# Straight programs over 32 graphs in place of a hardware loop over four steps

### What does this kernel compute?

```python
x = _layernorm(x + _L0_gnn_ref(x, adj, ...))   # attention: adj * exp(q k^T), row-normalised, times v
x = _layernorm(x + _L1_gnn_ref(x, adj, ...))   # adj * exp(leaky_relu(si + sj)), 3 hops, one weight each
x = _layernorm(x + _L2_gnn_ref(x, adj, ...))   # hypergraph conv on (adj != 0), hidden 512, norm, conv again
x = _layernorm(x + _L3_gnn_ref(x, adj, ...))   # mean of neighbours by adj, concat with x, linear, relu
```

### What does the change do?

`walk` no longer makes a loop: all turns are written out, `B + lags - 1` of them, and every wait value is a constant. The parts of the program and their order are the same, on each of the four engines. The loop registers go.

```diff
-def walk(eng, B, tick, lags, load_lags=()):
-    def peeled(k):
+def walk(B, tick, lags):
+    for k in range(B + lags - 1):
         def run(op, lag):
             m = k - lag
             if 0 <= m < B:
                 op(m % G, lambda ago=0: m + 1 - ago, lambda ago=0: 16 * (m + 1 - ago))
         tick(run, k)
 
-    first = lags - 1
-    last = first + (B - first) // G * G
-    for k in range(first):
-        peeled(k)
-    with eng.Fori(first, last, G) as i:
-        count = {o: eng.snap(i + (o + 1)) for o in range(-first - 1, G)}
-        loads = {q - lag: None for q in range(G) for lag in load_lags}
-        loads = {o: eng.snap(i * 16 + 16 * (o + 1)) for o in loads}
-        for q in range(G):
-            def run(op, lag):
-                o = q - lag
-                op((first + o) % G, lambda ago=0: count[o - ago], lambda ago=0: loads[o - ago])
-            tick(run, None)
-    for k in range(last, B + lags - 1):
-        peeled(k)
 
 def freed(eng, done, count):
-    if not isinstance(count, int) or count > 0:
+    if count > 0:
         eng.wait_ge(done, count)
...
-            walk(pool, B, tick, 5, load_lags=(0, 1))
+            walk(B, tick, 5)
...
-            walk(act, B, tick, 6, load_lags=(0, 3, 6))
+            walk(B, tick, 6)
...
-            walk(dve, B, tick, 5, load_lags=(0,))
+            walk(B, tick, 5)
...
-            walk(pe, B, tick, 4)
+            walk(B, tick, 4)
```

### Where does the old version spend its time?

The page is one execution under the profiler, slowest core; times in us unless marked ns, Lnnn a source line. Parts: engine busy times, 40 slices in busy tenths (PEclk is TensorE's granted clock), DMA queues, the critical chain, the costliest instruction groups (busy, mean ns, idle before and its releaser), DMA issues.

```text
span 1069.3 us, 22945 instructions
## 1 busy us (share of the span) xinstructions
PE 986.2 (92%) x7996; PEld 971.1 (91%) x7996; DVE 843.1 (79%) x3096; ACT 705.2 (66%) x1382; POOL 684.6 (64%) x713
## 2 busy tenths in 40 slices
PE   6778999989999999989999899989999899999863
PEld 5677999989999999989999899989999899999863
DVE  5658788868888688878888788887888788888743
ACT  3355677756777667757777677767777667777532
POOL 2246777756777577657677667776777667777531
PEclk9899999989999999999999999999999999999987
DMA  7011112112112112212121122121112211110000
GB/s 221 21 41 40 51 51 59 41 42 61 55 56 60 32 41 60 60 51 61 51 58 42 42 60 60 51 61 51 32 49 60 61 54 57 53 57 31 21 20 20
DMA packets 59098, 56.04 MB, mean 52 GB/s; under 512 B 6368, under 2 KB 58592, under 8 KB 58976
## 3 DMA queue, kind: packets, MB, share of 16 engines
q1 hardware_dynamic: 58976, 54.42, 17.4%
HBM read 46.02 MB, written 8.39 MB: 51 GB/s over the span
## 4 chain that ended last, share of the span: by engine, by line
PE 78%; DVE 10%; issue 6%; ACT 2%; POOL 2%; SPq 1%; DMA 0%; DVEq 0%; ACTq 0%; POOLq 0%
PE ps L1019 67%; PE ps L1083 4%; PE ps L1123 2%; PE ps L1026 2%; DVE K L837 2%; PE ps L1080 1%; SPq L266 1%; PE ps L1195 1%; DVE sm L742 1%; DVE Z L935 1%; DVE Z L777 1%; DVE RA L757 1%; PE ps L1117 1%; DVE GB L757 1%; POOL RB L340 0%
## 5 line engine op out<-in xcount | busy, mean ns | idle before, releaser
L1019 PE MATMUL ps<-Y,RB 128*128 128x258 f32 x1152 | 157.9, 286 | 10.3 <-POOL RB L340 5.9
L1019 PEld LDWEIGHTS ps<-Y,RB 128*128 128x128 f32 x1152 | 144.8, 190 | 12.4 <-POOL RB L340 8.4
L1019 PE MATMUL ps<-wk_hi,RA 128*128 128x256 f32 x768 | 150.4, 284 | 6.0 <-DVE Y L757 6.0
L344 POOL TENSOR_TENSOR sm<-sm,minus_half 128x2 f32<-128x2 f32 x128 | 101.6, 794 | 50.7 <-DVE sm L753 50.7
L1019 PEld LDWEIGHTS ps<-wk_hi,RA 128*128 128x128 f32 x768 | 124.1, 190 | 7.7 <-DVE Y L757 7.7
L447 ACT ACTIVATE X<-Z,sm 128x256 f32<-128x256 f32 x192 | 104.7, 597 | 19.4 <-POOL sm L346 19.4
L1019 PE MATMUL ps<-w_hi,RA 128*128 128x256 f32 x512 | 104.5, 287 | 5.5 <-DVE RA L757 5.5
L1019 PE MATMUL ps<-wk_lo,RA 128*128 128x256 f32 x384 | 108.9, 284 | 0.0
L340 POOL TENSOR_TENSOR RB<-E,RB 128x512 fp32r<-128x512 f32 x64 | 82.8, 1293 | 30.9 <-ACT RB L442 30.7
L340 POOL TENSOR_TENSOR RL<-R,RH 128x1024 fp32r<-128x1024 f32 x32 | 76.6, 2395 | 37.3 <-ACT RH L442 37.1
L742 DVE BATCH_NORM_STATS2 sm<-Z 128x6 f32<-128x256 f32 x256 | 95.7, 416 | 2.3
(11 more groups left out here) (180 smaller groups left out, 3194.8 us busy)
## 6 DMA issues: line engine op xcount, KB each, us to landing
A<-in_adjT SPq DMA_DIRECT2D x96, 256.0 KB, 2.8
xT<-in_xT SPq DMA_DIRECT2D x32, 256.0 KB, 2.7
x<-in_x SPq DMA_DIRECT2D x32, 256.0 KB, 2.8
out_x<-O SPq DMA_DIRECT2D x32, 256.0 KB, 2.2
st_w<-in_W2T SPq DMA_DIRECT2D x1, 512.0 KB, 6.3
st_w<-in_W1T SPq DMA_DIRECT2D x1, 512.0 KB, 6.5
st_w<-in_W3T SPq DMA_DIRECT2D x1, 512.0 KB, 6.2
st_bk<-in_bk SPq DMA_DIRECT2D x1, 384.0 KB, 6.1
```

The source lines that it names most:

```text
L344: pool.tensor_tensor(rstd(l, g), veps(l, g), minus_half[:, :], ALU.pow).then_inc(s["rs" + l], 1)
L1019: last = pe.matmul(out, lhs(k, a), rhs(k, b), start=(k == 0 and m == 0), stop=(k == kt - 1 and m == 2))
```

### How long did it take before?

| | before |
|---|---|
| median of 3 runs | 1074.05 us (1070.48 to 1075.38) |
| the profiled execution's own time | 1071.07 us |
| its span | 1069.3 us |
| mean granted TensorE clock | 0.977 |
| TensorE matmul busy | 986.2 us (92%) |
| VectorE busy | 843.1 us (79%) |
| ScalarE busy | 705.2 us (66%) |
| GpSimd busy | 684.6 us (64%) |
| chain that ended last, by engine | PE 78%, DVE 10%, issue 6%, ACT 2%, POOL 2% |

### Faster or slower?

Change in run time: -3.3%.

The kernel after took 1039.33 us (median of 4 runs, 1037.13 to 1039.70); the kernel before, run beside it, 1074.72 us (1070.48 to 1075.49). The ratio is 0.967, with a 95% interval of 0.964 to 0.971: 35.4 us less. The profiled execution took 1039.67 us, with a span of 1037.4 us and a mean granted clock of 0.980.

What follows compares the result with a forecast made beforehand. The prediction took TensorE to bound the kernel, at 29.56 us a steady turn. Removing 35.2 us of back edges from 1074.05 us gave 1038.9 us, with perhaps a microsecond more for loop entry: 1038 us, range 1028 to 1051.

Steps and rivals of the forecast that it cites:

- The bound: Steady loop turn: TensorE is busy for all of 29.56 us, VectorE for 25.59 us; the turn should stay at 29.56 us.
- The main term: 24 turns with six back edges: 744.59 us against 709.4 us for steady turns, so 35.2 us to be removed.
- The main cause: Back edges at the tops of loop bodies: 3.62 us of "issue" on TensorE, 1.75 us on VectorE a turn later.
- Whose edges: TensorE's edge turn took 34.16 us instead of 29.56, the one behind 30.90; no turn made longer by ScalarE or GpSimd alone.
- a smaller stop on VectorE in the turn behind: Top of VectorE's loop body, one turn after TensorE's edge: 1.75 us of "issue", in a turn of 30.90 us.
- prologue and drain: Code before and after the loops: straight already, so claimed to stay as they are.
- the entry into the loops: Start of the loops: perhaps a microsecond more of gain, beyond the 35.2 us.
- The rival that it named: Straight code starving engines: 4.63 us in every second of 28 formerly looped turns adds 65 us, giving 1104 us; slower: chance 0.04.

### Why was the prediction right?

- The bound: it said that TensorE bounds each turn and that a turn without an edge takes 29.56 us in straight code as in the loop. After the change 25 turns took 739.72 us, 29.59 us each, with TensorE busy for all of it at full clock.
- The main term: it put the cost of six back edges, read from turn lengths, at 35.2 us, and forecast 1038.9 us by the sum, 1038 us in the end. The measured time is 1039.33 us against 1074.72 us, 35.4 us less. Between the two traces the 25 turns gave back 34.4 us.
- The main cause: when a loop's branch goes back, the engine has to wait for code. The prediction named the back edges, not what in them costs. TensorE stood still for 3.06 to 3.69 us at each of its six edges before the change. With every loop cut into loops of one pass (the same registers, the same waits on them, the same closing compare-and-branch, but no jump back) the kernel took 1037.26 us, 36.4 us less than the kernel before beside it, so registers and branches that aren't taken cost nothing that can be measured. With the loops left in place and only a prefetch hint for the branch added, it took 1050.44 us against 1073.62 us, VectorE's stops at its own edges were gone, and the packets of the queue that serves the engines other than TensorE fell from 46 to 15. In the kernel before TensorE's compare-and-branches took 4.46 to 5.09 us where they go back, and in the loops of one pass, where none does, 67 to 96 ns; VectorE's took 55 to 72 ns before, whether they go back or not, and its stop came behind them, each time with a packet of instructions. The page "Advanced Engine Details and Errata" of the Trainium skill, section Control Flow Timing, puts a compare-and-branch at about 108 ns. The 67 to 96 ns of the branches that don't go back are somewhat less; by either figure the instruction itself is a small part of a gap of 3.1 to 3.7 us. A rest of 1.5 to 1.8 us in each of TensorE's gaps stayed with the hint, and what it is stays open.
- Whose edges: it put most on TensorE, a smaller stop on VectorE in the turn behind, and none on ScalarE and GpSimd alone. With TensorE alone straight the kernel took 1047.32 us (26.3 us less), and every fourth turn was still 30.9 to 31.0 us long. With the other three straight and TensorE looped it took 1067.88 us (5.7 us less), and those turns were 29.57 to 29.64 us. No turn was left long that a ScalarE or GpSimd edge would explain. VectorE was not made straight by itself: its share is read from the waits in the traces.
- What it didn't see in its own sum: the 35.2 us were not all idle time. 20.0 us were TensorE's gaps, 6.6 us were matmuls at a lower granted clock behind four of the six gaps (0.82 over the run behind the first, 1.00 behind the fifth), and 7.9 us the turns behind, where VectorE held TensorE up. The whole was right because it was taken from turn lengths and not from TensorE's "issue" rows, which give 20 us alone. The page "TensorE: Matmul & The Clock Gate" of the Trainium skill, in Part 1, says that an idle array goes to 1.2 GHz and a busy one to 2.4 GHz; the trace agrees in kind: over the 25 turns from 204.68 to 978.83 us the lower clock is seen only in and right behind the gaps.
- What it held fixed and wasn't: it said that prologue and drain stay as they are, and gave the entry into the loops perhaps a microsecond of gain. In the two profiled executions the part ahead of the same block was 1.7 us longer after the change and the drain 0.8 us longer. The same block three turns earlier starts between 114.56 and 119.10 us in the six traces of this study, in no order that follows the change, so I take the 1.7 us for scatter of the prologue; no gain at the entry can be seen. So the nearness of 35.2 us forecast to 35.4 us measured is in part luck: the same 25 turns gave 34.4 us, the two profiled executions differ by 31.4 us, and the executions of the kernel before spread over 5 us.
- The rival that it named, straight code that starves an engine again and again (1104 us), did not come, and its premise was a misreading. The 4.63 us of "issue" on the chain in the first turn were taken for GpSimd waiting for code. The waits of the kernel before from 50 to 58 us show that GpSimd waited there for a tile of ScalarE's, which had waited for VectorE, and no packet of code for the engines other than TensorE came between 44 and 58 us:

```profile
ACT RA L442 <- DVE R L874: 4.8, 1, 4.8
POOL RA L340 <- ACT RA L442: 4.7, 1, 4.7
```

After the change the same wait takes 4.58 us, once. The longest "issue" wait of TensorE's matmuls is 2.0 us, near the end and the same in both kernels. Straight code even fetched fewer packets for TensorE, 63 against 76.

### What carries over to other kernels?

Measure a loop's back edge by the length of the turn that holds it and of the turn behind it, against a turn without one; the "issue" row shows only the idle part (20.0 of 34.5 us here), and other engines' edges and the clock are in the rest. Here the bounding engine was busy through every turn, so nothing absorbed an edge, and the straight program gave all of it back with fewer packets fetched for that engine. Where the program would grow too long, fewer and longer passes (not tried here) or a prefetch hint on the branch are the next things to try; the hint alone gave 23 us here, where doing without the jump gave 36 us beside the same kernel. And before a row of "issue" is read as an engine without code, look at the engine's waits in that stretch.

### What did the runs show of the hardware?

- Behind gaps of 3.06 to 3.69 us on TensorE the granted clock was lower in ten of twelve cases in the two traces with such gaps (four of six in the kernel before, six of six with only TensorE looped), at a cost of 1.2 to 2.4 us each. The length alone doesn't decide it: 3.06 us was among the ten, and the two without were 3.14 us. Behind gaps of 1.49 to 1.84 us, in one execution of the kernel with hints, it was lower in none of six. In that execution to halve the gap saved more than half of its cost; the other three of that kernel were 3.0 to 7.0 us longer, at a lower mean clock, and have no trace here.
- TensorE's loop body is about 4 x 500 instructions (250 matmuls and 250 weight loads a turn), and at 1.03 MB / 15,992 = 64 bytes each it is 128 KB, by an estimate that leaves out the few register and semaphore instructions. Its passes fetched 10 packets of 16 KB each (60 from 204.68 to 949.27 us), enough for all of the body to be fetched again in every pass. The page "Advanced Engine Details and Errata" of the Trainium skill, section ISA Cache, gives TensorE 128 KB and lines of 16 KB. The packets of 16 KB agree for TensorE, while those of the other engines are 0.38 MB / 46 = 8 KB each; that a TensorE body well under 128 KB would not be fetched again wasn't tried.
- With the hint, the packets on q14 (the other engines' code) fell from 46 to 15, and VectorE's stop went away wholly, while TensorE's only halved. Between 260 and 811 us the queue brought 23 packets in the kernel before and none in the kernel with hints, though all three engines still looped. Why the other engines then fetched so much less was not followed up.
